# Moving norms and a high-part copy to ScalarE, counting router chunks one pair sooner, and interleaving padding stores in a fused attention and expert block

**Profile.** The page is one execution under the profiler, slowest core; times in us unless marked ns, Lnnn a source line. Parts: engine busy times, 40 slices in busy tenths (PEclk is TensorE's granted clock), DMA queues, the critical chain, the costliest instruction groups (busy, mean ns, idle before and its releaser), DMA issues.

```text
span 271.3 us, 5013 instructions
## 1 busy us (share of the span) xinstructions
PE 232.8 (86%) x1332; PEld 194.0 (72%) x1333; DVE 172.3 (63%) x475; ACT 91.3 (34%) x205; POOL 121.4 (45%) x124
## 2 busy tenths in 40 slices
PE   0879999998887947998899798999999999999900
PEld 0366998997876936954755676989999898989700
DVE  1984779789999796588849311444444444444594
ACT  1053362533331510717421423334333333334100
POOL 0644453543433371456757600354554545454520
PEclk9999999999997997999779755999999999999975
DMA  6891430504040550112228924554444443314978
GB/s 225 265 273 44 138 114 31 147 13 132 15 133 0 169 182 1 41 60 79 97 79 226 253 71 123 149 158 117 129 136 118 128 123 110 108 52 139 307 244 297
DMA packets 33567, 35.44 MB, mean 131 GB/s; under 512 B 4566, under 2 KB 31112, under 8 KB 33547
## 3 DMA queue, kind: packets, MB, share of 16 engines
q1 hardware_dynamic: 26768, 24.45, 31.0%
q0 software_dynamic: 3792, 8.43, 9.3%
q10 hardware_dynamic: 2987, 2.32, 3.1%
HBM read 22.41 MB, written 14.73 MB: 137 GB/s over the span
## 4 chain that ended last, share of the span: by engine, by line
PE 58%; issue 15%; DVE 13%; POOL 6%; DMA 3%; ACTq 2%; ACT 1%; POOLq 0%; DVEq 0%; SPq 0%
PE ps_nd L1351 11%; PE ps_o L1369 8%; PE ps_g L1369 7%; PE ps_nd L1304 7%; PE ps_kv L1360 4%; PE ps_kv L1119 4%; PE ps_kv L1130 3%; DMA wkv_sb<-in_wkvT 2%; PE ps_q L1343 2%; POOL ctx_lo L475 2%; DVE x_all L1096 2%; PE ps_t L1343 2%; POOL xnT_lo L475 2%; POOL ctx_hi L472 2%; PE ps_o L1182 1%
## 5 line engine op out<-in xcount | busy, mean ns | idle before, releaser
L546 POOL DMA_INDIRECT expert_out<-y_sb,xg x47 | 46.4, 988 | 58.5 <-DVE y_sb L1073 57.9
L519 POOL DMA_INDIRECT sent_rows<-pay,slot_u x32 | 32.1, 1002 | 17.3 <-issue 8.3
L1351 PE MATMUL ps_nd<-w_sb,xnT 128*128 x188 | 37.0, 321 | 0.0
L1065 DVE COPY xn<-ps_kv 88x256 f32<-88x256 f32 x47 | 19.8, 421 | 26.0 <-PE ps_kv L1360 26.0
L1351 PEld LDWEIGHTS ps_nd<-w_sb,xnT 128*128 128x128 f32 x188 | 29.3, 196 | 0.1
L1369 PE MATMUL ps_o<-w_sb,xn 88*128 x96 | 24.9, 381 | 0.0
L1304 PE MATMUL ps_nd<-w_sb,kv_space 88*128 88x256 f32 x64 | 23.1, 543 | 1.4 <-ACT early L647 1.4
L1369 PE MATMUL ps_g<-w_sb,xn 88*128 x92 | 23.7, 379 | 0.0
L1304 PEld LDWEIGHTS ps_nd<-w_sb,kv_space 88*128 88x128 f32 x64 | 17.5, 276 | 6.2 <-issue 2.3
L693 ACT ACTIVATE h_sb<-ps_nd 128x176 f32<-128x176 f32 x47 | 14.9, 317 | 13.3 <-PE ps_nd L1351 13.3
L1073 DVE TENSOR_SCALAR y_sb<-ps_o,xg 128x256 f32<-128x256 f32 x24 | 11.6, 484 | 12.2 <-PE ps_o L1369 12.2
(11 more groups left out here) (171 smaller groups left out, 508.9 us busy)
## 6 DMA issues: line engine op xcount, KB each, us to landing
xg<-sent_rows SPq DMA_DIRECT2D x47, 129.0 KB, 2.1
w_sb<-in_w SPq DMA_DIRECT2D x32, 176.0 KB
early<-expert_out SPq DMA_DIRECT2D x16, 256.0 KB, 4.5
ctx_sb<-in_ctxT SPq DMA_DIRECT2D x8, 256.0 KB, 2.7
out_x<-x_all SPq DMA_DIRECT2D x8, 256.0 KB, 2.8
sent_rows<-pad_row SPq DMA_DIRECT2D x11, 129.0 KB, 4.1
early<-in_x SPq DMA_DIRECT2D x1, 1280.0 KB, 14.7
sent_rows<-pad_row ACTq DMA_DIRECT2D x6, 129.0 KB, 4.0
```

Of the source, the lines that this page charges most:

```text
L519: pool.indirect_dma_start(sent_rows, bass.IndirectOffsetOnAxis(ap=slot_u[:, k, b:b + 1], axis=0), row, None).then_inc(s_sent[k][chunk], 16)
L546: pool.indirect_dma_start(expert_out, bass.IndirectOffsetOnAxis(ap=xg[:, t % RING, D:D + 1].bitcast(U32), axis=0), y_sb[:, t % YRING, :], ...
L1065: V.tensor_copy(hT[:, u % 2, :], ps_hT[u % 2]).then_inc(s_hT, 1)
L1351: last = mm(ps_h[u % 2], xgT[:, u % 2, k * P:(k + 1) * P], w1_sb[:, bass.ds(e * (KC * HID) + k * HID, HID)], start=(k == 0), stop=(k == KC ...
```

**Timings so far.**

| what | us |
|---|---|
| time, median of 3 runs (lowest to highest) | 273.25 (272.91 to 274.6) |
| the profiled execution's own time | 273.18 |
| its span in the trace | 271.3 |
| busy in the span: TensorE, VectorE, GpSimd, ScalarE | 232.8, 172.3, 121.4, 91.3 |
| mean granted TensorE clock, share of full | 0.926 |
| one pair of second norms on VectorE (chain of waits, from 127.63) | 0.77 |
| the copy of the context's high part on GpSimd (same view, at 62.30) | 1.05 |
| its low part on GpSimd (at 63.42) | 1.27 |
| gather of one expert tile, median from issue to landing | 2.1 |

**Computes.**

```
xn  = layernorm(x)
q   = feature(xn @ Wq.T);  gate = sigmoid(xn @ Wg.T + bg)       # 16 heads of 16
k,v = split(ctx @ Wkv.T);  k = feature(k)                       # feature(x) = x+1 if x>0 else exp(x)
num = q @ sum_s(k v);  den = q . sum_s(k) + 1e-6                # per tile and head
x2  = x + tanh(g_xattn) * ((num / den * gate) @ Wo.T)
xn2 = layernorm(x2)
scores = sigmoid(xn2 @ gate_w.T)        # keep the best 2 of 4 groups, then the best 2 experts
out = silu(xn2 @ sw1) @ sw2 + sum over the 2 experts of weight_e * (silu(xn2 @ w1[e]) @ w2[e])
y   = x2 + tanh(g_ffn) * out
```

**Patch.** Both layer norms leave VectorE. GpSimd now makes a scale and a shift from mean and variance, in four small operations, and ScalarE applies them with one activation per tile. ScalarE also copies the high part of the context, which GpSimd did. On VectorE each chunk's routing is spread over two places of a pair's step (`early` and `late`). TensorE counts chunks 0 and 1 in steps 5 and 7, right behind the output projection of the pair before and ahead of `attend`, where before it did so in steps 6 and 7 ahead of the key projection; the banks that hold the counts change accordingly. ScalarE issues five padding stores, one behind each of several shared sums, where it issued six in a row; SyncE issues eleven where it issued ten.

```diff
-    PADS_ACT = 6
+    PADS_ACT = 5
...
-        places = [bank[:, 0:CE] for bank in (ps_o, ps_o, ps_o, ps_t)]
+        places = [bank[:, 0:CE] for bank in (ps_t, ps_t, ps_o, ps_t)]
...
+            def norm_scale(n, mv, less_mean, var, rstd, shift, aggregated, widened, scaled, done, normed):
+
+                pool.wait_ge(aggregated, n + 1)
+                if not isinstance(n, int) or n >= 1:
+                    pool.wait_ge(normed, n)
+                nc.gpsimd.tensor_tensor(less_mean[:, :], mv[:, :, 0], minus_one[:, :], ALU.mult)
+                nc.gpsimd.tensor_tensor(var[:, :], mv[:, :, 1], eps[:, :], ALU.add).then_inc(widened, 1)
+                pool.wait_ge(widened, n + 1)
+                nc.gpsimd.tensor_tensor(rstd[:, :], var[:, :], minus_half[:, :], ALU.pow).then_inc(scaled, 1)
+                pool.wait_ge(scaled, n + 1)
+                nc.gpsimd.tensor_tensor(shift[:, :], less_mean[:, :], rstd[:, :], ALU.mult).then_inc(done, 1)
...
             def split_ctx(i):
 
                 pool.wait_ge(s_ctx, 16 * (i + 1))
-                pool.wait_ge(s_kv_ps, i)
-                high_part(ctx_sb[:, :, :], ctx_hi)
-                pool.wait_ge(s_hi, splits + i - 1)
+                pool.wait_ge(s_ctx_hi, i - 1)
                 low_part(ctx_sb[:, :, :], ctx_hi, ctx_lo, s_ctx_lo)
...
             with pool.Fori(2, PAIRS - 2) as i:
+                second_rstd(i - 2)
                 split_normed(i)
-                second_rstd(i - 2)
                 split_ctx(i + 1)
                 first_rstd(i + 2)
+            second_rstd(PAIRS - 4)
             split_normed(PAIRS - 2)
-            second_rstd(PAIRS - 4)
+            send(0, 0)
             split_ctx(PAIRS - 1)
-            send(0, 0)
+            second_rstd(PAIRS - 3)
             split_normed(PAIRS - 1)
-            second_rstd(PAIRS - 3)
+            send(1, 0)
+            second_rstd(PAIRS - 2)
             send(0, 1)
-            second_rstd(PAIRS - 2)
-            send(1, 0)
             second_rstd(PAIRS - 1)
             send(1, 1)
...
+            def norm(i, rows, out, rstd, shift, ready, done):
+
+                act.wait_ge(ready, i + 1)
+                for t in range(2):
+                    last = nc.scalar.activation(out(t), rows[:, bass.ds(2 * i + t, 1), :].rearrange("p a d -> p (a d)"),
+                                                ACT.Identity, bias=shift[:, t:t + 1], scale=rstd[:, t:t + 1])
+                last.then_inc(done, 1)
+
+            def ctx_high(i):
+                act.wait_ge(s_ctx, 16 * (i + 1))
+                act.wait_ge(s_kv_ps, i)
+                nc.scalar.copy(ctx_hi[:, :, :], ctx_sb[:, :, :]).then_inc(s_ctx_hi, 1)
...
                 nc.scalar.copy(xnT[:, :, :].rearrange("p k t -> p (k t)"), ps_t[:, :]).then_inc(s_xnT, 1)
+                if norm_too:
+                    second_ln(i - 2)
...
-            with act.Fori(2, PAIRS) as i:
-                front(i, False, True)
+            ctx_high(2)
+            first_norm(2)
+            with act.Fori(2, PAIRS - 1) as i:
+                front(i, False, True, True)
                 second_norm(i - 2)
                 back(i, False)
+                ctx_high(i + 1)
                 score_exp(i - 2)
+                first_norm(i + 1)
...
-            shared_out(0)
+            shared_out(0, 0)
+            shared_out(0, 1)
             shared_hidden(2)
             act.wait_ge(s_pad_at, 1)
-            pads(0, PADS_ACT)
-            shared_out(1)
+            pads(0, 1)
             shared_hidden(3)
-            shared_out(2)
-            shared_out(3)
+            for g in range(1, N // SG):
+                for h in range(2):
+                    n = 2 * g + h - 1
+                    shared_out(g, h)
+                    pads(min(n, PADS_ACT), min(n + 1, PADS_ACT))
...
                 if counted is not None:
                     read_places(counted)
-                if there(i + 1):
-                    first_norm(i + 1, False)
-                if there(i - 2):
-                    second_norm(i - 2)
                 key_features(i, first)
                 if not first:
                     gated(i - 1)
-                if routing is not None:
-                    routing()
+                if early is not None:
+                    early()
                 query_features(i, first)
...
                 mask_summary(i, first)
                 if there(i + 2):
                     aggregate(stats1, mv1, s_ln1)
+                if late is not None:
+                    late()
                 if not first:
                     residual(i - 1)
...
-            step_of_pair(PAIRS - 4, route_first_half)
-            step_of_pair(PAIRS - 3, route_second_half)
-            step_of_pair(PAIRS - 2, place_and_route, 0)
-            pick_expert(0, 1)
-            pick_expert(1, 1)
-            payload(1)
-            step_of_pair(PAIRS - 1, place_next, 1)
+            step_of_pair(PAIRS - 4, lambda: group_scores(0), lambda: mask_and_pick(0))
+            step_of_pair(PAIRS - 3, lambda: pick_second(0), lambda: place(0))
+            step_of_pair(PAIRS - 2, lambda: group_scores(1), lambda: mask_and_pick(1))
+            second_payload(0)
+            step_of_pair(PAIRS - 1, lambda: pick_second(1), lambda: place(1))
...
             for i in range(2, PAIRS):
+                if i == PAIRS - 2:
+                    pe.wait_ge(s_places, 1)
                 transpose_first(i)
-                if i >= PAIRS - 2:
-                    pe.wait_ge(s_x2, i - 1)
-                    count_slots(i - PAIRS + 2)
                 project_split(i)
-                if i >= PAIRS - 2:
-                    pe.wait_ge(s_places, i - PAIRS + 3)
                 transpose_attention(i - 1)
...
                 project_out(i - 1)
+                pe.wait_ge(s_sce, i - 1)
+                if i == PAIRS - 3 or i == PAIRS - 1:
+                    count_slots((i - PAIRS + 3) // 2)
                 attend(i, False)
-                pe.wait_ge(s_sce, i - 1)
```

More of the change, by code:

```diff
@@ L145, in moe_block_kernel @@
         var2 = sb("var2", [P, 2])
+        less_mean1 = sb("less_mean1", [P, 2])
+        less_mean2 = sb("less_mean2", [P, 2])
+        minus_one = sb("minus_one", [P, 2])
+        eps = sb("eps", [P, 2])
+        shift1 = sb("shift1", [P, 2])
+        shift2 = sb("shift2", [P, 2])
         rstd1 = sb("rstd1", [P, 2])
@@ L291, in moe_block_kernel @@
         s_rstd2 = sem("rstd2_ready")
+        s_shift1 = sem("shift1_ready")
+        s_shift2 = sem("shift2_ready")
         s_xn = sem("xn_ready")
@@ L298, in moe_block_kernel @@
         s_w_lo = sem("weights_split")
+        s_ctx_hi = sem("ctx_high_ready")
         s_ctx_lo = sem("ctx_split")
@@ L565, in _, with first_norm, second_ln @@
             act.dma_start(gw_sb[:, :, :], gate_wT.rearrange("(k p) n -> p k n", p=P)).then_inc(s_gw, 16)
+            def norm(i, rows, out, rstd, shift, ready, done):
[8 more added lines that the diff above has]
+                nc.scalar.copy(ctx_hi[:, :, :], ctx_sb[:, :, :]).then_inc(s_ctx_hi, 1)
+            def first_norm(i):
+                if not isinstance(i, int) or i >= 1:
+                    act.wait_ge(s_xnT_ps, i)
+                norm(i, x_all, lambda t: xn[:, t, :], rstd1, shift1, s_shift1, s_xn)
+            def second_ln(j):
+                norm(j, x2_all, lambda t: pay[:, bass.ds(2 * j + t, 1), 0:D].rearrange("p a d -> p (a d)"),
+                     rstd2, shift2, s_shift2, s_xn2)
+            first_norm(0)
             act.wait_ge(s_small, 48)
@@ L571, in _, with front @@
             kv_v = ps_kv[:, :].rearrange("p (t n) -> p t n", t=2)
-            def front(i, first, split):
+            def front(i, first, split, norm_too=False):
                 if not first:
@@ L620, in _ @@
             back(0, True)
+            first_norm(1)
             act.dma_start(w1_sb[:, SHARED * KC * HID:].rearrange("p (k n) -> p k n", k=KC),
@@ L626, in _ @@
             back(1, False)
-            with act.Fori(2, PAIRS) as i:
-                front(i, False, True)
+            ctx_high(2)
+            first_norm(2)
+            with act.Fori(2, PAIRS - 1) as i:
+                front(i, False, True, True)
                 second_norm(i - 2)
                 back(i, False)
+                ctx_high(i + 1)
                 score_exp(i - 2)
+                first_norm(i + 1)
+            front(PAIRS - 1, False, True, True)
+            second_norm(PAIRS - 3)
+            back(PAIRS - 1, False)
+            score_exp(PAIRS - 3)
             def shared_hidden(g):
@@ L640, in shared_hidden, with shared_out @@
                 last.then_inc(s_hs, 1)
[L642 to L649, removed]
+            def shared_out(g, h):
+                b0 = SGT * g + 2 * h
+                act.wait_ge(s_dn_ps, 2 * g + h + 1)
+                nc.scalar.activation(x_all[:, b0:b0 + 2, :],
+                                     ps_down[h][:, :].rearrange("p (t d) -> p t d", t=2),
```

(93 more changed lines are left out.)

8 lines of the change are left out of this document (4 added, 4 removed).

**Outcome.** Faster: a run takes 3.0% less time than it did.

The changed kernel takes 264.01 us (median of 4 runs, 263.01 to 267.0); the kernel before, beside it, 273.08. The ratio is 0.970, with a 95% interval from 0.964 to 0.976. Ratios here are formed from the executions in the faster of two states alone, against those of the kernel before beside them, and so differ a little from quotients of the medians, which take in all executions. The profiled execution has a span of 261.2 us against 271.3.

What follows compares the result with a forecast made beforehand. Pairs with routing were taken as bound by VectorE and TensorE waiting for it, undisturbed pairs by TensorE. 7.5 + 1.5 + 2.6 = 11.6 off 273.25 gave 262 us, between 257.5 and 268.

Steps and rivals of the forecast that it cites:

- the pairs that carry routing: Three pairs of token tiles, 46.0 us against 34.5 undisturbed: about two thirds of the 11.5 us excess back, 7.5 us.
- the tail: Behind the pairs: the two last norms leave VectorE's chain, 1.5 us gained.
- the padding stores: Ahead of the experts: interleaving removes the shared sums' wait, but SyncE's stores limit the gain to 2.6 us.
- the placement of routing: In the pairs: routing split in two, the second piece where TensorE projects and attends; part of the 7.5 us.
- the norms' 1.7 us: In each pair: two norms of about 0.77 us and two small operations leave VectorE, some 1.7 us.
- ScalarE's six stores: Issued from 143.63 to 150.34 us, 1.12 each, while the shared sums wait; interleaving was to remove this wait.
- The expert stage: The 47 expert tiles at the end of the kernel: stays as it is, no gain counted.
- SyncE's stores: Ahead of the experts: eleven stores need 12.3 us, 4.1 to land, about 2 to gather; from 143.6 that is 162.
- The prediction's rival: Norm scale chain ahead of key exponentials holds six pairs by 2.5 us each: 15 us lost, 277 us; slower 0.06.

**Why the prediction was right in the time and wrong in two of its terms.**

The prediction was 262 us, as 11.6 us off: 7.5 from the pairs that carry routing, chiefly because two norms leave VectorE; 1.5 from the tail; 2.6 from the padding stores, which were to stop holding the shared sums. Measured are 264.01 us against 273.08, 9.1 off; by the ratio of 0.970 it is some 8.2. That the sum came so near is in part luck: a gain that it did not count, and one that the clock brought, stand where two of its terms failed.

**The main cause.** The gain comes from two parts of the change, of about equal size as far as the intervals tell: the copy of the context's high part, moved from GpSimd to ScalarE, and the new places of routing and counting. Both shorten the stretch in which VectorE and TensorE wait for each other while routing runs beside the last pairs. With the copy alone moved, the kernel took 0.987 of its time (0.980 to 0.994). With routing and counting in their new places, and the padding interleaved, but norms, GpSimd's order and high part as before, it took 0.987 (0.979 to 0.996). The product, before rounding, is 0.975, and the kernel with both, norms as before, measured 0.975 (0.968 to 0.982). The whole change measured 0.970 (0.964 to 0.976). Undone one at a time in the changed kernel, the copy costs 4.8 us (268.81) and the places of routing and counting 4.1 (268.13). Small reorderings of the tail on TensorE, ScalarE and VectorE, which the diff above cuts short, are part of the change, too, and no run undoes them by themselves.

**The pairs: right in size, wrong in cause.** The last attend, where TensorE starts the attention of the last pair, moved from 115.36 to 108.72 us, 6.6 us earlier where 7.5 were forecast. The prediction gave this to the norms that leave VectorE and to the placement of routing. The norms did not bring it. With them back on VectorE, and GpSimd's order of before, the kernel took 265.12 us, 1.1 more, which the intervals do not tell from nothing, and its last attend came at 104.53, earlier still. The step that failed is that the norms' 1.7 us, taken off VectorE, shorten each of these pairs: in the first of the last four VectorE was busy 10.33 us with the norms and 8.04 without, but TensorE throughout in both, and the pair took 11.42 and 11.63 us. In the profiles the norms' new way through GpSimd and ScalarE lengthens the pairs and shortens the tail behind them. The placement did bring its share: with routing and counting put back the kernel took 268.13 us, 4.1 more, and TensorE again waited 2.91 us for the chosen experts, and 2.50 us in another pair for the masked summary that VectorE makes behind the query features. Of the two counts only that of the first chunk comes a pair sooner; that of the second stays in the last step and moves behind the output projection.

**What the prediction left out: the high part.** It was counted nowhere in the sum. Put back on GpSimd, it cost 4.8 us (268.81). The reason can be read in the kernel before, where VectorE's short operations lie beside GpSimd's copies:

```profile
75.92 1.10 DVE L851 TENSOR_TENSOR wkv_sb<-wkv_sb,cst 128x64 f32<-128x64 f32 x1
77.06 0.22 DVE L852 TENSOR_REDUCE wkv_sb<-wkv_sb 128x4 f32<-128x64 f32 x1
77.31 1.06 DVE L853 TENSOR_TENSOR wkv_sb<-cst,wkv_sb 128x64 f32<-128x64 f32 x1
...
79.18 0.23 DVE L851 TENSOR_TENSOR wkv_sb<-wkv_sb,cst 128x64 f32<-128x64 f32 x1
```

```profile
75.90 1.04 POOL L472 TENSOR_TENSOR ctx_hi<-ctx_sb,cst 128x512 fp32r<-128x512 f32 x1 [2.37 <-DMA ctx_sb<-in_ctxT]
77.02 1.27 POOL L475 TENSOR_TENSOR ctx_lo<-ctx_sb,ctx_hi 128x512 fp32r<-128x512 f32 x1
```

The operation of line 851 reads two tensors of SBUF. It takes 0.23 us at 79.18, and 1.10 at 75.92, where GpSimd's copy had started 0.02 us earlier. The one at 77.31 ends at 78.37, just behind GpSimd's low part, which ends at 78.29 and stays on GpSimd in the changed kernel, at another place of the pair. The reduction between them reads one tensor, runs inside GpSimd's operation and takes its usual 0.22. The Trainium skill, "SBUF — State Buffer", section "Who interferes with whom", states that a VectorE instruction with two SBUF inputs contends with a GpSimd instruction that reads SBUF, and that `tensor_reduce` on trn2 never does. The trace agrees with both: 1.10 us against 0.23, and 0.22 beside GpSimd. So the copy made VectorE's share of a routing pair longer, though no wait of TensorE for the context's parts shows. With the copy alone moved, VectorE was busy 0.47, 0.63 and 0.71 us less in the first three of the last four pairs, for the same instructions, and 0.65 more in the fourth. With it put back in the changed kernel, VectorE was busy 1.08, 0.69, 0 and 0.74 us more in the last four pairs, which grew by 1.05, 0.73, 0 and 0.76 us at the same granted clocks. The last attend comes 2.7 us later, 2.5 of them by these pairs; of the rest of the 4.8, some 1.6 us is the landing of the last send (4.28 us against 2.66), for which no run shows a cause.

**The padding: wrong.** The step that failed is that ScalarE's six stores, from 143.63 to 150.34 us, held the shared sums for as long, and that interleaving them removes this wait. TensorE had work of its own until 149.76 and then waited 1.41 us for ScalarE's next copy, so no more than that was to be had. With the padding alone changed TensorE waited 1.90 us at this place, since the last group's hidden activation now stood ahead of the copy, and the kernel took 274.18 us, ratio 1.005 (1.001 to 1.008). With the padding put back in the changed kernel it took 264.29 us instead of 264.01, within the uncertainty. The chain of waits showed the stores because they ended last; it did not show that TensorE's own work ended half a microsecond earlier. The last four sums' 12.77 us were no part of this wait either: TensorE was busy throughout, at a granted clock of 0.55. At 1.00 the same sums take 7.14 us, in either order of the stores: the kernel with the high part alone moved, and its six stores in a row, has them at 7.15.

**The tail and the experts.** From the last attend to the count of the last chunk it was 25.13 us before and 24.27 after, 0.9 less where 1.5 were forecast; with the norms and GpSimd's order put back it was 26.49, so in these profiles the norms do shorten the tail. The expert stage did not change, as forecast: 106.5 and 106.3 us from its start. The experts start 9.9 us earlier in the profiles, 2.4 more than the attend and the tail explain. Before, the sums at half clock ended at 163.9, some 2 us behind the first gathered tile (issued at 159.62, 2.1 to landing); after, they end 5.28 us ahead of it, and from the gather's issue to the experts it is 2.15 us instead of 5.14. That the padding's 2.6 seemed to be there is therefore mostly the clock's doing and the sums' earlier start. What now sets the start is GpSimd's last send, and not SyncE's stores, as the prediction had it, though by an estimated 1 us only.

**The way to a slower time.** The prediction's rival, that GpSimd's four operations and ScalarE's two would hold the key exponentials in each pair, did not come: the pair ahead of the routing takes 11.80 us from attend to attend, before 11.51. The order on GpSimd matters, though. With the norms on VectorE, and the scale of the second norm still ahead of the low part, a pair took 12.19 us and the kernel 268.41.

**Left open.** How much of the whole gain is the clock cannot be told. In the profile with the copy alone moved, TensorE's 1.62 us in the third pair, out of 3.27 at the last attend, belong to it. The clock fell to about half in the pairs, in the tail and in the sums, at places that differ from profile to profile: the run with the padding put back keeps 1.00 in its pairs, where the changed kernel falls to 0.65 and 0.50 from 100 to 104 us, and loses it in the sums, where the changed kernel keeps it. Over all ten profiles the last four sums ran at 1.00 in five of seven with the stores interleaved and in one of three with six stores in a row, which does not settle whether their order has a part in it.

**What to carry to other kernels.**

Before work is priced by the engine that it leaves, look at what its operations did to the neighbour: VectorE instructions of one shape whose duration jumps fivefold beside a GpSimd operation are a cost of GpSimd's work, and here moving that work to ScalarE gave VectorE 0.47 to 0.71 us back in three pairs of four. A row in the chain of waits names what ended last; what a change of it is worth is at most the time that the waiting engine stood idle, read from its own timeline: here 1.41 us, where the stores' rows spanned 6.7. And a stage that takes nearly twice as long as its matmuls at full clock, as the sums did with 12.77 us against 7.14, should be compared by the granted clock first, before a wait is blamed.

**What the runs showed of the hardware that was not expected.**

- Two tensors read from SBUF by VectorE while GpSimd runs an elementwise operation: 1.10 and 1.06 us, instead of 0.23. A one-tensor reduction beside the second of these operations: 0.22, unchanged.
- The operation that adds 1 to the scores, which reads one tensor of SBUF and a constant, was held as well: 0.89 us beside GpSimd's copy, 0.19 without it.
- The shared sums, TensorE busy throughout: 7.14 us at a granted clock of 1.00, 13.99 at 0.50. The clock fell behind a stretch of waiting (0.57 us busy of the 2.50 ahead of the 13.99), but not behind each: in the changed kernel TensorE was busy 0.60 us of the 2.50 ahead of the 7.14, and the clock stayed at 1.00.
